# A mixture-of-experts layer under a 256-step recurrence: paired states on the low weights, and a new order for loads, logits, gate turn, start products and fillers

## The diff under test

The pairs: the high parts of the states lie side by side in one ring of 64 slots. In a step `weights_low` now works on one half of the rows of z (m even or odd, by turns), with the high parts of two successive states at once, so that it has two products instead of four; at the end of a chunk single products stay. The loads: x of chunks 1 to 3 and of chunks 4 to 7 are two transfers, after the fifth and sixth piece of weights, instead of one after the seventh. The logits of the later chunks come in these two parts, right after T6. The turn of the later gates stands before D10 instead of in step 1, its copy before the residuals; the product of the first state (`start`) follows D11 instead of D8; Wh is split last. After the experts' work there are three fillers per step instead of two.

```diff
-X_AFTER, WX_AFTER, WH_AFTER = 7, 12, 13
+X_AFTER, WX_AFTER, WH_AFTER = {5: slice(1, 4), 6: slice(4, 8)}, 12, 13
+LOGIT_PARTS = [range(0, 1)] + [range(tiles.start, tiles.stop) for tiles in X_AFTER.values()]
+IDLE_MMS = 3
-        idle[t] = budget // 2 if next_d[0] == CHUNKS else 0
+        idle[t] = budget * IDLE_MMS // PASSES if next_d[0] == CHUNKS else 0
 FIRST_PE = (
-    "T0 T1 time_bias logits0 T2 T3 T4 D0 T5 T6 D1 T7 D2 D3 logits1 T8 T9 turn_gates T10 spread0 spread1 T11 D4 T12 "
-    "D5 T13 D6 T14 D7 T15 D8 start D9 D10 D11 inputs"
+    "T0 T1 time_bias logits0 T2 T3 T4 D0 T5 T6 logits1 logits2 D1 turn_gates T7 D2 T8 spread0 D3 T9 spread1 T10 T11 "
+    "D4 T12 D5 T13 D6 T14 D7 T15 D8 D9 turn_later D10 D11 start inputs"
 ).split()
 FIRST_ACT = (
-    "squash0 scores0 bias squash1 squash2 squash3 scores1 squash4 squash5 wx squash6 squash7 squash8 wh squash9 "
-    "squash10 squash11"
+    "squash0 scores0 bias squash1 squash2 squash3 scores1 squash4 squash5 squash6 wx squash7 squash8 squash9 "
+    "squash10 squash11 wh"
 ).split()
 FIRST_DVE = (
...
-    "routeB11 product7 routeB12 routeB13 product8 routeB14 routeB15 product9 routeB16 wh product10 routeB17 product11 "
-    "routeB18 routeB19 residual0 residual1 routeB20 routeB21"
...
+    "product7 routeB11 routeB12 product8 routeB13 routeB14 product9 routeB15 routeB16 product10 routeB17 routeB18 "
+    "product11 routeB19 routeB20 routeB21 copy_gates residual0 residual1 wh"
 ).split()
-        state_parts = [sb(f"state_parts{i}", [P, KT, 2 * SEQS], F16) for i in range(4)]
+        state_parts = sb("state_parts", [P, KT, 2 * STEPS, 2 * SEQS], F16)
+        def slot(t):
+            return (t + 2) % (2 * STEPS)
         def high_part(t):
-            return state_parts[(t - 1) % 4][:, :, SEQS:2 * SEQS]
+            return state_parts[:, :, slot(t - 1), SEQS:2 * SEQS]
         def low_part(t):
-            return state_parts[t % 4][:, :, 0:SEQS]
+            return state_parts[:, :, slot(t), 0:SEQS]
             def turn_later_gates():
                 pe.wait_ge(routed[1], ROUTED[1])
+                pe.wait_ge(hs_done, SHARED + EXPERTS // 2)
             def weights_low(t):
...
+                across = (t + 2) % STEPS == 0
                 for m in range(KT):
-                    for k in range(KT):
-                        mm(z(t + 1, m), wh(wh_lo, k, m), high_part(t)[:, k, :])
+                    if (t + m) % 2 == 0 and not across and t + 2 < TIME:
+                        for k in range(KT):
+                            mm(z(t + 1, m, 2), wh(wh_lo, k, m),
+                               state_parts[:, k, slot(t - 1):slot(t - 1) + 2, SEQS:2 * SEQS])
+                    elif (t + m) % 2 == 0 or t == 0 or (t + 1) % STEPS == 0:
+                        for k in range(KT):
+                            mm(z(t + 1, m), wh(wh_lo, k, m), high_part(t)[:, k, :])
...
                 weights_high(t)
                 moe(t)
-                if t == TURN_STEP:
-                    turn_later_gates()
                 for _ in range(IDLE[t]):
                     mm(up[0][:, 0:2 * P], ones[:, 0:P], ones[:, :], True)
```

More of the change, by code:

```diff
@@ L174 @@
 PE_WORK, ACT_WORK, DVE_WORK, IDLE = plan()
-TURN_STEP = 1
 FIRST_PE = (
-    "T0 T1 time_bias logits0 T2 T3 T4 D0 T5 T6 D1 T7 D2 D3 logits1 T8 T9 turn_gates T10 spread0 spread1 T11 D4 T12 "
-    "D5 T13 D6 T14 D7 T15 D8 start D9 D10 D11 inputs"
+    "T0 T1 time_bias logits0 T2 T3 T4 D0 T5 T6 logits1 logits2 D1 turn_gates T7 D2 T8 spread0 D3 T9 spread1 T10 T11 "
+    "D4 T12 D5 T13 D6 T14 D7 T15 D8 D9 turn_later D10 D11 start inputs"
 ).split()
 FIRST_ACT = (
-    "squash0 scores0 bias squash1 squash2 squash3 scores1 squash4 squash5 wx squash6 squash7 squash8 wh squash9 "
-    "squash10 squash11"
+    "squash0 scores0 bias squash1 squash2 squash3 scores1 squash4 squash5 squash6 wx squash7 squash8 squash9 "
+    "squash10 squash11 wh"
 ).split()
 FIRST_DVE = (
[6 rows of a table removed]
[6 rows of a table added]
 ).split()
@@ L259, in moe_rnn @@
         b_loaded = sem("b_loaded")
-        x_loaded = [sem(f"x_loaded{i}") for i in range(2)]
+        x_loaded = [sem(f"x_loaded{i}") for i in range(1 + len(X_AFTER))]
         w_loaded = [sem(f"w_loaded{i}") for i in range(len(PIECES))]
@@ L337, in _ @@
                 sp.dma_start(w_raw[:, a:b], w_in[a * P:b * P].rearrange("(p n) -> p n", p=P)).then_inc(w_loaded[n], 16)
-                if n + 1 == X_AFTER:
-                    sp.dma_start(x[:, 1:], x_in[P * KT * TOK:].rearrange("(p n) -> p n", p=P)).then_inc(x_loaded[1], 16)
+                if n + 1 in X_AFTER:
+                    tiles = X_AFTER[n + 1]
+                    part = x_in[tiles.start * P * KT * TOK:tiles.stop * P * KT * TOK]
+                    sp.dma_start(x[:, tiles], part.rearrange("(p n) -> p n", p=P)
+                                 ).then_inc(x_loaded[1 + list(X_AFTER).index(n + 1)], 16)
                 if n + 1 == WX_AFTER:
@@ L387, in time_bias, with logits @@
                 ins.then_inc(t_bias_done, 1)
-            def logits(group):
-                tiles = (range(0, 1), range(1, ALL_TILES))[group]
-                if group == 0:
+            def logits(part):
+                tiles = LOGIT_PARTS[part]
+                if part == 0:
                     pe.wait_ge(small_loaded, 16)
-                else:
+                elif part == 1:
                     pe.wait_ge(routed[0], LOGIT_OPS)
-                pe.wait_ge(x_loaded[group], 16)
+                pe.wait_ge(x_loaded[part], 16)
                 for n in tiles:
@@ L399, in logits @@
                         ins = mm(logit_bank[:, n * EXPERTS:(n + 1) * EXPERTS], x[:, n, k, :],
-                                 small[:, RW + k * EXPERTS:RW + (k + 1) * EXPERTS], n == tiles[0] and k == 0)
+                                 small[:, RW + k * EXPERTS:RW + (k + 1) * EXPERTS], part < 2 and n == tiles[0] and k == 0)
                 ins.then_inc(logits_done, 1)
@@ L441, in up_mm @@
                         pe.wait_ge(x_loaded[0], 16)
-                if k == 0 and c == 1 and i == 0:
-                    pe.wait_ge(x_loaded[1], 16)
                 ins = mm(up_bank(c, i), w_raw[:, col:col + P], x[:, c, k, :], k == 0, k == KT - 1)
@@ L520, in weights_high @@
                         for k in range(KT):
-                            ins = mm(z(t + 1, m, 2), wh(wh_hi, k, m), state_parts[t % 4][:, k, :])
+                            ins = mm(z(t + 1, m, 2), wh(wh_hi, k, m), state_parts[:, k, slot(t), :])
                 else:
@@ L549, in _ @@
                     turn_first_gates()
+                if what == "turn_later":
+                    turn_later_gates()
                 if what == "spread":
@@ L701, in routing @@
                     dve.wait_ge(t_bias_copied, 1)
-                    dve.wait_ge(logits_done, group + 1)
+                    dve.wait_ge(logits_done, (1, len(LOGIT_PARTS))[group])
                 elif op == LOGIT_OPS:
@@ L857, in _ @@
                     routing(1, n)
+                if what == "copy_gates":
+                    copy_gates()
                 if what == "split_gates":
@@ L870, in _ @@
                 moe(t)
-                if t == TURN_STEP + 1:
-                    copy_gates()
                 if t >= GROUP and t % GROUP == ADD_SLOT:
@@ L894 @@
     x_first = np.ascontiguousarray(x_np[:, 0]).reshape(CORES, -1)
-    x_later = np.ascontiguousarray(x_np[:, 1:].transpose(0, 2, 1, 3, 4, 5)).reshape(CORES, -1)
-    x_np = np.concatenate([x_first, x_later], axis=1)
+    x_later = [np.ascontiguousarray(x_np[:, tiles].transpose(0, 2, 1, 3, 4, 5)).reshape(CORES, -1)
+               for tiles in X_AFTER.values()]
+    x_np = np.concatenate([x_first] + x_later, axis=1)
     w1, w3, wx = cols(L0_cond_sw1), cols(L0_cond_sw3), rows(L1_cond_Wx)
```

## The computation

```python
# layer 0: mixture of experts, x is (32, 256, 256), condition t_emb (32, 256)
shared_out = (silu(x @ sw1.T) * (x @ sw3.T)) @ sw2.T              # hidden 512
s = sigmoid(x @ router_w.T + (t_emb @ router_t_w.T)[:, None, :])  # 8 experts
topk_idx = top_k(s + router_bias, 2)
gates = s[topk_idx] / (sum(s[topk_idx]) + 1e-9)
routed_out = sum over the experts e of gates[e] * (gelu(x @ rw1[e].T) @ rw2[e].T)   # hidden 128
x = x + (shared_out + routed_out) / 3
# layer 1: recurrence over the 256 steps, h0 = cond
h = tanh(h @ Wh + x[:, t] @ Wx + b)     # Wh is 256 x 256
out = x + all the h
```

## The kernel as it stood

| | us |
|---|---|
| median of 3 runs | 236.31 |
| the profiled execution's own time | 236.96 |
| span of its slowest core (core 5) | 235.2 |
| spans of all cores | 226.7 to 235.2 |
| TensorE matmul busy | 226.8 (96%) |
| VectorE, ScalarE busy | 93.1, 85.1 |
| one wait of TensorE for VectorE's low part of a state, 40.6 to 43.1 us | 2.5 |
| useless fillers, 81 | 29.9 busy |

### Profiler output for the unedited kernel

One profiled execution on the slowest core, in us unless ns is written; L12 is line 12 of the kernel. 1 busy time (PEld: TensorE's weight loads), 2 busy tenths in 40 slices (PEclk: granted clock), 3 DMA queues, 4 the chain that ended last, 5 costly groups with the idle time before them and its releaser, 6 DMA issues.

```text
span 235.2 us, 7793 instructions; the slowest of 8 cores (226.7 to 235.2 us)
## 1 busy us (share of the span) xinstructions
PE 226.8 (96%) x3193; PEld 218.0 (93%) x3193; DVE 93.1 (40%) x469; ACT 85.1 (36%) x615; POOL 1.5 (1%) x11
## 2 busy tenths in 40 slices
PE   7889989699999999999999999999999999999996
PEld 6879988699999999999999999999999999888885
DVE  1626434132354336344534454444444443221221
ACT  2204224133344434444444344344433443222221
POOL 2000000000000000000000000000000000000000
PEclk9995899657999999999999999999999999755555
DMA  4995003200012002300120012001300000000000
GB/s 130 303 305 175 0 3 89 98 0 3 0 34 84 4 0 33 84 3 0 35 85 3 3 31 84 4 3 31 84 3 3 24 3 3 1 25 0 4 14 11
DMA packets 5550, 10.59 MB, mean 45 GB/s; under 512 B 1104, under 2 KB 2570, under 8 KB 5514
## 3 DMA queue, kind: packets, MB, share of 16 engines
q1 hardware_dynamic: 5366, 9.99, 14.8%
q10 hardware_dynamic: 148, 0.10, 0.1%
HBM read 9.01 MB, written 1.08 MB: 43 GB/s over the span
## 4 chain that ended last, share of the span: by engine, by line
PE 90%; DMA 5%; DVE 2%; issue 1%; SPq 0%; ACT 0%; DVEq 0%
PE up L379 38%; PE rec L379 27%; PE acc L379 23%; DMA gate_bc<-scratch 2%; PE spare L379 2%; DMA w_raw<-w_in 2%; DMA scratch<-comb_t 1%; DVE u L791 0%; DVE hs L801 0%; DVE b_parts L783 0%; SPq L337 0%; SPq L335 0%; ACT state_parts L625 0%; DVE hit L715 0%; DVE top L713 0%
## 5 line engine op out<-in xcount | busy, mean ns | idle before, releaser
L379 PE MATMUL up<-x,w_raw 128*128 128x128 f32 x512 | 91.7, 303 | 0.6 <-DMA w_raw<-w_in 0.6
L631 ACT ACTIVATE spare<-rec 128x8 f32<-128x8 f32 x256 | 41.5, 162 | 122.6 <-PE rec L379 122.6
L841 DVE TENSOR_TENSOR state_parts<-spare,state_parts 128x8 f16<-128x8 f32 x255 | 42.5, 167 | 107.5 <-ACT spare L631 101.8
L379 PEld LDWEIGHTS up<-x,w_raw 128*128 128x128 f32 x512 | 70.5, 199 | 1.1 <-DMA w_raw<-w_in 0.8
L379 PE MATMUL acc<-hs,w_raw 128*128 128x128 f32 x384 | 69.4, 306 | 1.0 <-DVE hs L801 0.8
L379 PE MATMUL rec<-state_parts,wh_hi 128*128 128x8 f16 (+1 forms) x1052 | 62.9, 166 | 2.5 <-DVE state_parts L841 2.5
L379 PE MATMUL rec<-state_parts,wh_lo 128*128 128x4 f16 x1020 | 64.8, 168 | 0.3 <-ACT state_parts L625 0.3
L379 PEld LDWEIGHTS rec<-state_parts,wh_lo 128*128 128x128 f16 x1020 | 54.1, 101 | 6.5 <-ACT state_parts L625 2.4
L379 PEld LDWEIGHTS acc<-hs,w_raw 128*128 128x128 f32 x384 | 53.5, 202 | 1.3 <-DVE hs L801 1.0
L379 PEld LDWEIGHTS rec<-state_parts,wh_hi 128*128 128x128 f16 x1052 | 45.0, 97 | 2.7 <-DVE state_parts L841 2.6
L625 ACT ACTIVATE state_parts<-rec 128x8 f16<-128x8 f32 x255 | 43.9, 172 | 4.7 <-PE rec L379 4.7
(11 more groups left out here) (65 smaller groups left out, 49.9 us busy)
## 6 DMA issues: line engine op xcount, KB each, us to landing
w_raw<-w_in SPq DMA_DIRECT2D x14, 256.0 KB, 10.2
gate_bc<-scratch SPq DMA_DIRECT2D x7, 512.0 KB, 4.7
x<-x_in SPq DMA_DIRECT2D x1, 896.0 KB, 9.6
out<-x SPq DMA_DIRECT2D x7, 128.0 KB, 1.8
w_raw<-w_in SPq DMA_DIRECT2D x2, 128.0 KB, 3.5
small<-s_in SPq DMA_DIRECT2D x1, 256.0 KB, 12.1
x<-x_in SPq DMA_DIRECT2D x1, 128.0 KB, 2.5
out<-x SPq DMA_DIRECT2D x2, 64.0 KB, 2.0
```

The costliest lines, as they stand in the source:

```text
L379: return pe.matmul(dst, w, v, start=start, stop=stop, skip_group_check=True)
L631: act.activation(state(t), z(t), ACT.Tanh, scale=1.0 / Z_SCALE).then_inc(h_done, 1)
L841: dve.tensor_tensor(low_part(t), state(t), high_part(t), ALU.subtract).then_inc(h_lo_done, 1)
```

## Measured

Run time went down by 5.9%.

The changed kernel takes 222.82 us (median of 4 runs, 222.15 to 223.28) against 236.73 us of the kernel before on the same chip (4 runs, 236.19 to 239.82); the ratio is 0.9409, 95% interval 0.9291 to 0.9527. That is 13.9 us less. The forecast was 217 us with a range of 211 to 228.

A forecast was written before the change was run, and what follows sets the result against it. TensorE, always busy from 44 us on, was taken as the bound, the recurrence's loop just under it. 236.3 - 7.5 - 7.5 - 1 - 5.4 = 215 us with the clock held, 227 without; forecast 217, range 211 to 228.

The forecast's parts named there:

- The pairs: Recurrence steps: low products paired for two states save 0.035 us per step over about 215 steps, 7.5 us.
- The gates and the half clock after them: Early recurrence: later chunks' gates land some 5 us earlier, so the wait and the half clock after it go; 7.5 us.
- The tail: Last some 40 steps: third filler holds full clock (chance 0.55), 5.4 us less; if not, 6.7 us more.
- the slack of the loop: Gap from VectorE's low part ending (101.03 us) to high products starting (101.12), said to allow nearly 0.045 us less per step.
- The first part: Before the recurrence: ordering logits earlier and moving the start products behind D11 gives about 1 us.
- The sum: Whole kernel: 236.3 - 7.5 - 7.5 - 1 - 5.4 = 215 us with the clock held, 227 without; 217 taken.
- The way to a slower time: Tail stays at half clock (6.7 us), pairs give nothing, clock falls elsewhere as long as before: about 238 us.

## Looking back

### Why the prediction was right on the outcome and 6 us too low

The kernel became 13.9 us faster (236.7 to 222.8), and the main cause is that its recurrence became shorter, on the slowest core from 200.2 to 182.5 us. Three separate effects shorten it: the wait for the gates of the later chunks and the half clock after it are gone (steps 10 to 40 take 8.8 us less, of which some 0.7 is the pairs), three fillers instead of two keep the clock at full in the last 40 steps (5.0 us less), and the low products made for two states at once, the pairs, shorten a step (0.021 us each, 3.6 us over 175 steps). Each was shown by undoing it alone, against 222.8 us: with the gates turned in step 1 of the recurrence again the kernel took 226.5 us, with two fillers 226.0 us, with four single low products per step 227.8 us. In the profiles of these runs the recurrence took 183.8 to 188.7, 185.2 to 185.6 and 187.1 us on the eight cores, against 182.5 on all of the changed kernel. The three differences in time add up to 11.9 us of the 13.9. The rest isn't settled; the cores differ in where they lose time, and only the slowest counts. The later start products and the later split of Wh were not undone alone.

Step by step:

- **The gates and the half clock after them: forecast 7.5 us, right.** In the profiles steps 10 to 40 became 8.8 us shorter on the slowest core, about 8.1 without the pairs. The loads of the spread gates were issued 3.6 us earlier, at 33.8 us instead of 37.3. The forecast's reading, that a core which kept its clock gains only the wait, holds too: of the kernel before, core 6, at full clock throughout and with a wait of 1.0 us, needed 23.6 us for these steps and core 5, with a wait of 2.5 us, 30.6, and all cores of the changed kernel need 21.8. Undoing this part cost only 3.7 us in the time: in the profile of that run the core that was hit hardest (27.9 us for these steps) started its recurrence at 30.9 us, and the slowest core, which started at 35.2, needed 26.4.
- **The tail: forecast 5.4 us if three fillers hold the clock, right.** It took 5.0 us less, at full clock with steps of 0.71 us. With two fillers the clock fell to half 6.4 to 7.5 us after the first filler, and the tail took 31.2 to 31.5 us instead of 28.4. The forecast gave holding a chance of only 0.55, so that it held is in part luck. Three fillers were said to fill about half of a step; from the 0.58 us that two take at half clock it is 0.44 of 0.70 us, over six tenths, and measured were 0.47 of 0.71 (205.28 to 205.75). The 5.4 us go with 36 steps of 0.15 us, and not with the 40 that the forecast names. The Trainium skill says on the page TensorE: Matmul & The Clock Gate, in "What's actually happening", that the default state of the clock is the throttled one and that activity releases it; the tail of this case fits that, with 0.50 granted under two fillers and 1.00 under three.
- **The pairs: forecast 0.035 us per step and 7.5 us, measured 0.021 us per step, 3.6 us from state 40 to 215 and about 4.6 us in the whole recurrence.** This is the first mis-sized term. The forecast set the two missing products (0.045 us) against the slack of the loop and said the loop allows nearly that, because VectorE ended at 101.03 us and the high products started at 101.12. But 0.05 to 0.06 us of these 0.09 are the hand-over from VectorE to TensorE, which fewer products cannot shorten; only 0.03 were slack. After the change the high products start 0.06 us after VectorE's end, and the step is the loop's: leaving one of the two remaining low products out as well left it at 0.71 us. So the loop takes 0.71 us, and the forecast had reckoned with 0.70. The 0.71 could be read beforehand from the first filler steps of the kernel before, which ran at full clock; the two full states in the rows below the list start 0.71 us apart.
- **The first part: forecast 1 us less from the new order of the work, measured nothing gained.** This is the second mis-sized term. On core 5 the first full state came at 35.0 us against 32.1 before. Over the eight cores the mean is 32.1 against 32.0 us, the earliest 28.8 against 30.5, the latest 35.0 against 34.0. What differs is how long the clock stands at half in the first part, and that the forecast left out: 3 to 10 us by core before, none (core 6) to about 14 us (core 5, from about 14 to 28 us) after. Cores with the same time at half start alike in both kernels: with some 3 us at 30.5 to 30.7 us before and 30.8 to 30.9 after, with some 7 us at 32.1 to 32.4 and 32.2, with some 10 us at 33.3 to 34.0 and 33.5 to 34.3. With loads and logits in the old order the range over the cores was 30.8 to 36.1 us, and the time 222.9 us, so the new order of these isn't the cause of a late start either. The late start also counts for more now: before, the core that started last (34.0 us) had one of the short recurrences (192.7 us) and wasn't the slowest; now all take 182.5 us, and the core that starts last is the slowest. In the profiles of four other runs with the changed kernel's first part (two fillers, single low products, one or both low products left out) the last core started at 34.2 to 36.0 us. Why the clock stays at half so differently long stayed open; the wait for x in the middle of the logits doesn't decide it, since it was 1.2 us on core 5 and on core 2, whose clock was at half for some 3 us only.
- **The sum.** 215 us was the forecast for a held clock, 7.8 below the measured 222.8. On core 5 the pairs gave 2.9 us less than forecast (4.6 of 7.5), the first part 3.9 less (2.9 us lost, 1 forecast as gained) and the tail 0.4 less, the gates 0.6 more: 6.6 us. The rest is that the time fell by 0.9 us less than the span of core 5 did (13.9 against 14.8) and that the kernel before now stands at 236.7 instead of 236.3 us. The middle of 217 doesn't follow from the forecast's own chances: 215 us at 0.55 and 227 at 0.45 make 220.4, which is nearer to what was measured.
- **The way to a slower time** needed half clock in the tail, no gain from the pairs and another fall of the clock as long as the one that went away. Neither of the first two happened; the third did on core 5, with about 14 us at half clock in the first part against 7 before. The forecast puts this way at about 238 us; its terms (6.7 more for the tail, the wait of 2.5 and the 1 us of the first part less) make 239.5.

Two successive full states of the kernel before, in its first filler steps at full clock, core 5:

```profile
199.65 0.16 ACT L631 ACTIVATE spare<-rec 128x8 f32<-128x8 f32 x1 [0.48 <-PE rec L379]
200.36 0.16 ACT L631 ACTIVATE spare<-rec 128x8 f32<-128x8 f32 x1 [0.46 <-PE rec L379]
```

The granted clock of the first part, in windows of the kernel after, core 5:

```profile
12.00:16.00 4.00, 2.96 (x19) 2.96 (x20) 1.61 (x8) 0.10 (x1) 0.00 (x0) 0.78 0.99 312
16.00:20.00 4.00, 4.00 (x20) 3.72 (x19) 1.41 (x6) 1.71 (x3) 0.00 (x0) 0.50 1.02 300
20.00:24.00 4.00, 4.00 (x17) 3.54 (x18) 1.25 (x6) 0.28 (x1) 0.00 (x0) 0.50 0.21 76
```

and core 6 of the same execution:

```profile
12.00:16.00 4.00, 3.62 (x33) 3.52 (x33) 2.88 (x16) 0.48 (x2) 0.00 (x0) 1.00 0.99 319
16.00:20.00 4.00, 4.00 (x33) 3.62 (x32) 2.24 (x11) 1.60 (x3) 0.00 (x0) 1.00 1.00 315
20.00:24.00 4.00, 4.00 (x38) 4.00 (x37) 3.14 (x18) 1.80 (x6) 0.00 (x0) 1.00 0.33 120
```

The columns after the window are its length and busy time and count of PE, PEld, DVE, ACT and POOL, then the granted clock, the DMA share and GB/s. From 20 to 24 us core 6 issues 38 matmuls where core 5 issues 17.

### What to carry to other kernels

A busy engine in a page is not yet the bound: where a recurrence runs beside it, take the loop's period from a stretch in which the engine has little to do, and subtract the hand-over between engines (0.05 to 0.06 us here) before a gap is called slack; only the difference of the two periods can be won. Useless work off the critical path can pay where it keeps the clock at full, and the number of fillers should be tried, since two cost 3.2 us against three. When the slowest of eight cores is the metric, look at the spread: the core whose clock fell after the wait took 7 us longer for 30 steps than the one whose clock did not, 1.5 of them for its longer wait. And once one stage takes the same time on all cores, the stage with the widest spread left decides, here the first part.

### What the runs showed of the hardware that was not expected

- Work taken away made the step longer. With both low products left out, the high products started 0.14 us after VectorE's end instead of 0.06, and the step went from 0.71 to 0.77 us; with one of them left in, it was 0.71. The Trainium skill says on the page TensorE: Matmul & The Clock Gate, in "Architectural detail: the array is 16× 32×32, not 1× 128×128", that TensorE can pull weight loads ahead of matmuls in flight. In the run without low products the load of the first high product started at 100.98 us, 0.11 after VectorE's end, so it was not ahead of the wait.
- One and the same program had its first full state between 28.8 and 35.0 us on the 8 cores of one execution, although TensorE's wait for x differed by no more than 0.8 us (0.4 to 1.2), while the 255 steps after it took 182.5 us on each. The start goes with the time that the clock stood at half: none on the core that started at 28.8 us, about 14 us on the one that started at 35.0.
- Three filler products per 0.71 us step held the full clock, and two did not, though the windows show TensorE busy for 4.00 of 4.00 us in both: in the kernel before, all eight cores were at half clock from 204 us on at the latest, and in the changed kernel with two fillers the clock of the slowest core fell between 194 and 198 us.
